# A two-layer transformer on one core: the last attention group with the first half's gate and up products between its steps

## The chip, the cores and the metric

One core of a Trainium2 chip runs one program. The metric is the device time of an execution in microseconds (us). TensorE (PE) multiplies, and its weight loads have a row of their own (PEld); VectorE (DVE), ScalarE (ACT) and GpSimd (POOL) work on elements; SyncE (SP) issues most transfers. Each engine takes its instructions in the order in which the program gives them, and waits at each for the counters (semaphores) that it names.

## What is computed

Two layers over 1024 tokens of width 256. Each normalises its input and adds an attention and a feed-forward part, both fed by the same normalised input:

```python
xn = _layernorm(x)
x = x + _L0_attn_ref(xn, wq, wk, wv, wo) + _L0_ffn_ref(xn, lut, gate_idx, up_idx, down_idx)
xn = _layernorm(x)
x = x + _L1_attn_ref(xn, w_q, w_k, w_v, w_o) + _L1_ffn_ref(xn, ...)
```

The case lies in layer 0. Its attention is causal, with 16 heads of 128 in 4 groups that share keys and values. Its feed-forward weights are indices into a table of 16 numbers:

```python
w = lut[idx]                                   # for gate, up and down
h = silu(x @ w_gate.T) * (x @ w_up.T)          # 688 wide
return h @ w_down.T
```

Layer 1 has 16 heads of 16, a shared feed-forward part and 8 experts of which each token takes 2.

## The kernel before

All of layer 0's fp32 numbers are multiplied as a large and a small part (`..h`, `..l`, fp32r): `mm3` makes three products, large by large, large by small, small by large. The large part is a copy by ScalarE, the small one a subtraction by VectorE (GpSimd for loaded weights).

The attention runs over the four groups g = 0 to 3. A group is a list of steps, written out by hand as a text (`EVEN` for groups 0 and 2, `ODD` for 1 and 3), and every engine walks the same list and does its own share of each step, so that the list sets the order on each engine. Tiles of 128 queries are numbered i (or u) = 0 to 7, tiles of keys j = 0 to i, and the steps are:

- `Sih`: score unit of tile i from head h on (1, 2 or 4 heads), products by TensorE into banks 0 and 1 or 2 and 3 of PSUM, in turn. A unit waits until the unit two before it has its exponentials. `Mih` is its minimum (VectorE, `nmin`), `Eih` its exponentials (ScalarE, `prob`, with sums). The last unit is S73, the one before it S72.
- `Ru`: reciprocal of the sums (VectorE). For tiles 4 to 7 SyncE sends it through HBM and back to all partitions.
- `Tuj`: block (u, j) of the probabilities transposed by TensorE (four heads, line 1593) into bank 4 or 5, its large part `pth` (ScalarE, line 988) and small part `ptl` (VectorE, line 1227). A transposition waits for the `ptl` of the one two before it.
- `Vuj`: weighing of the values by block (u, j), three products (`pth,vh`, `ptl,vh`, `pth,vl`). After Vuu VectorE normalises (`on`, lines 1240 and 1243) and GpSimd splits (`oh`, `ol`, lines 773 and 775).
- `Ou`: output projection of tile u, 12 products with `oh`, `ol`, and VectorE's addition to `acc`.
- `I`, `B`, `L`: the table of layer 0's feed-forward. A quarter of the indices belongs to each group. `B` (ScalarE, `from_on`, line 947) makes a mask, `L` (VectorE, COPY_PREDICATED, line 1177) writes the entries that it selects into `w0` (named `w` in the rows); 30 of each per group, `B` at most three ahead of `L`.
- `P`, `N`: projections of the next group's queries and keys, and of values.

In group 3 there is nothing left to project, and four of the `P` steps become `W0` to `W3`: a quarter of the gate and up weights each is split into `w0h` (ScalarE, line 928) and `w0l` (VectorE, line 1202), after the group's last exponentials. The gate and up weights come from the indices of groups 0 to 2, the down weights from those of groups 2 and 3.

Behind group 3 stands the feed-forward of layer 0. Two more parts of weights (the down ones) are split. The gate and up products run in two halves of 512 tokens and six units of 128 columns, n = 0 to 5 and 6 to 11: 12 products of 512 columns per unit (6 for the last, which packs 48 gate and 48 up columns), into banks 0 and 1 or 2 and 3 in turn. Then Silu (ScalarE, `act0`, line 1015), the product with up (VectorE, `hid0`, line 1285), and the parts `hid0h` (line 1009) and `hid0l` (line 1274). Unit 0 waits for all four parts of the weights. O7 stands behind unit 1. Then come the down products of the half (`w0h,hid0h` in the rows), which wait for the `hid0l` of their unit. After the first half's, VectorE normalises the first four tiles for layer 1 while the second half runs.

SyncE loads the router and layer 1's weights once `acc` has O7, and GpSimd splits them (lines 801 and 803).

## Time and profile before

| | us |
|---|---|
| median of 3 runs | 725.36 (722.22 to 728.01) |
| the profiled execution | 724.73 |
| its span, first to last instruction | 723.0 |
| PE busy | 677.5 (94%) |
| DVE busy | 544.1 (75%) |
| ACT busy | 454.9 (63%) |
| POOL busy | 205.9 (28%) |

The chain that ended last runs 78% over PE, 10% over DVE and 4% over ACT. The mean granted clock of TensorE is 0.986 of its full 2.4 GHz. Group 3 of the first attention begins at about 333 us in the span and the down products of the first half at about 445. A row of the timeline has the start, the length, the engine, the line, the operation and `out<-in`; in brackets stands the idle time of the engine before it and what ended it. A PE row's end is modelled, since products are pipelined: its pace is read from start to start.

### The profile page before, as it was taken

The page shows a single profiled execution, that of the slowest core. Times are in us where ns is not written, and L with a number is a line of the kernel's source. Part 1 is how long each engine was busy: PE and PEld are TensorE (multiplying, and loading weights), DVE is VectorE, ACT ScalarE, POOL GpSimd, SP SyncE. Part 2 cuts the span into 40 slices and gives each one's busy share as a digit, 9 for nine tenths or more (in the row PEclk, how much of TensorE's full clock was granted, in tenths as well). Part 3 has the DMA queues.
Part 4 walks back from the last instruction along what each step waited for, and adds up shares of the span by engine and source line. Part 5 has one row for each costly group of instructions (what it writes and reads, how often), then busy time and mean ns, then how long its engine had stood idle before and what let it go on. Part 6 is the DMA issues. An engine that isn't in the chain of part 4 may idle for free.

```text
span 723.0 us, 11614 instructions
## 1 busy us (share of the span) xinstructions
PE 677.5 (94%) x4228; PEld 497.6 (69%) x4232; DVE 544.1 (75%) x946; ACT 454.9 (63%) x907; POOL 205.9 (28%) x233
## 2 busy tenths in 40 slices
PE   7999999999999999999999769999898898989896
PEld 4788888788888888887888658787644433333225
DVE  6588888798987788887989874668588787778203
ACT  2687676787776877767877753437432454666673
POOL 4223120452313231213312115617164411211120
PEclk9999999999999999999999999999999999999799
DMA  5200101100101101000001007104999000000001
GB/s 192 89 1 1 30 16 52 60 2 15 30 1 52 61 1 31 16 16 0 3 16 30 1 16 206 29 1 119 221 201 157 5 1 2 1 3 1 2 0 59
DMA packets 18712, 31.45 MB, mean 43 GB/s; under 512 B 4392, under 2 KB 9512, under 8 KB 18528
## 3 DMA queue, kind: packets, MB, share of 16 engines
q1 hardware_dynamic: 18224, 28.35, 15.8%
q0 software_dynamic: 432, 2.36, 1.6%
q8 instruction: 34, 0.56, 0.3%
q14 instruction: 22, 0.18, 0.1%
HBM read 28.72 MB, written 4.24 MB: 46 GB/s over the span
## 4 chain that ended last, share of the span: by engine, by line
PE 78%; DVE 10%; ACT 4%; issue 3%; DMA 2%; POOL 2%; SPq 1%; POOLq 0%; DVEq 0%; ACTq 0%
PE ps L1476 67%; PE ps L1593 9%; DVE low L1363 3%; POOL xhid L858 2%; DMA qs<-rows 1%; ACT pt L1099 1%; ACT prob L974 1%; DVE w L1177 1%; DVE xn L1146 1%; DVE stats L1128 1%; DVE xhid L1421 1%; DVE acc L1269 1%; SPq L716 1%; DMA share<-shares 1%; DMA acc<-x 1%
## 5 line engine op out<-in xcount | busy, mean ns | idle before, releaser
L988 ACT ACTIVATE pth<-ps 128x512 fp32r<-128x512 f32 x144 | 84.4, 598 | 59.3 <-PE ps L1593 43.2
L1363 DVE TENSOR_REDUCE low<-ps 128x1 f32<-128x512 f32 (+3 forms) x192 | 96.0, 550 | 20.5 <-PE ps L1476 20.3
L1099 ACT ACTIVATE pt<-ps 128x512 f32<-128x512 f32 (+3 forms) x192 | 81.4, 497 | 45.3 <-PE ps L1476 44.5
L1227 DVE TENSOR_TENSOR ptl<-ps,pth 128x512 fp32r<-128x512 f32 x144 | 96.6, 682 | 16.2 <-ACT pth L988 15.8
L773 POOL CAST oh<-on 128x512 fp32r<-128x512 f32 x32 | 24.2, 757 | 287.6 <-DVE on L1243 180.6
L1216 DVE TENSOR_REDUCE nmin<-ps 128x1 f32<-128x640 f32 (+6 forms) x88 | 89.9, 1021 | 17.7 <-PE ps L1476 16.9
L974 ACT ACTIVATE prob<-ps,nmin 128x128 f32<-128x128 f32 (+7 forms) x128 | 94.1, 744 | 11.8 <-DVE nmin L1216 11.6
L1177 DVE COPY_PREDICATED w<-from_on,lut_sb 128x544 f32<-128x544 int16 x120 | 101.2, 881 | 0.1
L947 ACT ACTIVATE from_on<-idxb,below 128x544 bf16<-128x544 bf16 x120 | 84.9, 744 | 3.8 <-DVE w L1177 3.7
L1593 PE MATMUL ps<-ident,prob 128*128 128x128 f32 x576 | 83.6, 274 | 3.7 <-DVE ptl L1227 3.7
L1593 PEld LDWEIGHTS ps<-ident,prob 128*128 128x128 f32 x576 | 66.6, 141 | 12.3 <-DVE ptl L1227 4.4
L1476 PE MATMUL ps<-qs,ks 99*128 99x512 bf16 (+3 forms) x192 | 59.3, 338 | 10.5 <-DMA qs<-rows 6.2
L1476 PE MATMUL ps<-kh,qh 128*128 128x512 f32 (+4 forms) x192 | 61.8, 376 | 2.8 <-ACT prob L974 2.7
L1476 PE MATMUL ps<-pth,vh 128*128 128x512 f32 x144 | 64.2, 446 | 0.0
L1476 PE MATMUL ps<-ks,qs 96*128 96x512 bf16 (+3 forms) x192 | 58.1, 331 | 5.3 <-DVE low L1363 4.9
L1476 PEld LDWEIGHTS ps<-qs,ks 99*128 99x128 bf16 x192 | 17.5, 98 | 59.7 <-ACT pt L1099 33.8
L1476 PE MATMUL ps<-ptl,vh 128*128 128x512 f32 x144 | 57.3, 398 | 0.0
L1476 PE MATMUL ps<-pth,vl 128*128 128x512 f32 x144 | 57.1, 397 | 0.0
L1476 PE MATMUL ps<-kh,ql 128*128 128x512 f32 (+4 forms) x192 | 55.3, 342 | 0.0
L1476 PE MATMUL ps<-kl,qh 128*128 128x512 f32 (+4 forms) x192 | 55.1, 341 | 0.0
L870 POOL TENSOR_SCALAR_AFFINE_SELECT pt<-pt 128x512 f32<-128x512 f32 x32 | 20.3, 634 | 119.3 <-ACT pt L1099 119.2
L1476 PE MATMUL ps<-maskb,identb 128*128 128x128 bf16 (+2 forms) x236 | 53.6, 230 | 0.0
(222 smaller groups left out, 1542.5 us busy)
## 6 DMA issues: line engine op xcount, KB each, us to landing
rbc<-sums SPq DMA_DIRECT2D x16, 256.0 KB, 4.2
qs<-scratch SPq DMA_DIRECT2D x24, 128.0 KB, 9.3
ks<-scratch SPq DMA_DIRECT2D x24, 128.0 KB, 10.5
wq_st<-wqk SPq DMA_DIRECT2D x4, 640.0 KB, 6.0
idx_st<-idx SPq DMA_DIRECT2D x4, 544.0 KB, 4.5
wo_st<-wo SPq DMA_DIRECT2D x4, 512.0 KB, 3.6
share<-shares SPq DMA_DIRECT2D x4, 512.0 KB, 7.5
acc<-x SPq DMA_DIRECT2D x2, 512.0 KB, 4.5
```

The costliest lines, as they stand in the source:

```text
L773: pool.tensor_copy(oh[:, u % 2, :], on[:]).then_inc(osplit, 1)
L870: pool.affine_select(out=slots, in_=slots, compare_op=ALU.is_ge, fill=0.0, base=0, pattern=[[0, HG], [1, P]], channel_multiplier=-1).then_ ...
L947: act.activation(from_on[:, n % MASKS, :], idxb[:, cols], ACT.Relu, bias=below[:, j:j + 1]).then_inc(s_mask, 1)
L974: ins = act.activation(probabilities(i, h), unit_scores(i, h0)[:, k, :, :], ACT.Exp, scale=-1.0, bias=nmin[:, i % 2, h:h + 1], accum_out=s ...
L988: act.activation(pth[:, b % PT_RING, :], src, ACT.Copy).then_inc(tr_h, 1)
L1099: act.activation(pt1[:, n % PT1_RING, 0:q1 - q0], ps[:, n % AHEAD, 0:q1 - q0], ACT.Exp, scale=-1.0).then_inc(b_e, 1)
L1177: dve.copy_predicated(piece, from_on[:, n % MASKS, :].bitcast(I16), lut_sb[:, j:j + 1].broadcast_to([P, PIECE // 2])).then_inc(s_piece, 1)
L1216: dve.tensor_reduce(nmin[:, i % 2, h:h + n], unit_scores(i, h), AX_XY, ALU.min).then_inc(nm, 1)
L1227: dve.tensor_tensor(ptl[:, b % PT_RING, :], ps[:, T_BANK + ENTRY_NO[key] % 2, :], f32(pth[:, b % PT_RING, :]), ALU.subtract).then_inc(tr_l, 1)
L1363: dve.tensor_reduce(dst, ps[:, bank:bank + -(-width // BANK), :].rearrange("p b n -> p (b n)")[:, 0:width], AX_X, ALU.min).then_inc(a_min, 1)
L1476: return pe.matmul(out_, l, r, start=first, stop=last, skip_group_check=True, **kw)
L1593: ins = pe.transpose(o, src, ident[:])
```

## The change

Group 3 gets a list of its own, `LAST`. It holds the steps of the attention in another order, the parts of the weights as `W0` to `W7`, and `F0` to `F5`: the gate and up units of the first half. F0, F1 and F2 stand between T66 and V77, F3 and F4 behind V77, and F5 behind O7, which is an ordinary step again. Per engine, the end of the list reads from S73 on (TensorE): T65 V63 T66 F0 V64 V65 T70 T71 V66 F1 T72 T73 V70 O5 V71 T74 V72 T75 F2 T76 V73 V74 T77 O6 V75 V76 V77 F3 F4 O7 F5. VectorE has, from the minimum M73 on: T65 L L T66 L F0 L L T70 T71 V66 L F1 T72 T73 L L L O5 T74 L T75 R7 L F2 T76 W3 T77 L O6 L L W4 V77 W5 W6 W7 F3 F4 O7 F5. ScalarE has from E73 on: F0 B B T70 T71 B B F1 T72 T73 B B T74 B T75 B B F2 T76 W3 T77 W4 B B W5 W6 W7 F3 F4 F5. W0, W1 and W2 stand further ahead, between tiles 5 and 7.

To make that possible, the gate and up weights are laid out by unit: parts 0 to 5 are 512 columns each (256 the last), one per unit, and parts 6 and 7 the down weights, 768 each. A unit waits for its own part only. Units 0 and 1 wait for the exponentials that free their banks, the later ones as before for the `hid0` two before. Parts 0 to 5 no longer wait for the group's last exponentials, only for the look-ups of groups 0 to 2. Some tiles have changed their places in SBUF: `act0` and `hid0` now lie where `kh` and `kl` lie, the parts of `hid0` (one tile now, `hid0p`) where `qh` and `vh` lie, and the last two of them wait for the last weighing. The down products of the first half wait for all eight parts and for the last addition to `acc`.

```diff
+W0_PARTS = IT0 + 2
+LAST = """
...
+V71 B T74 B V72 L T75 B B R7 L F2 T76 W3 V73 V74 T77 L O6 V75 L L W4 B B V76 V77 W5 W6 W7 F3 F4
+O7 F5
+"""
-STEPS = [attention_steps(EVEN), attention_steps(ODD)]
+STEPS = [attention_steps(EVEN), attention_steps(ODD), attention_steps(LAST)]
...
-    if g < G - 1:
-        return STEPS[g % PAIR]
-    kept = [st for st in STEPS[g % PAIR] if st[0] != "P" or st[1] in (0, 2, 4, 6)]
-    return [("W", st[1] // 2) if st[0] == "P" else st for st in kept]
+    return STEPS[g % PAIR if g < G - 1 else PAIR]
...
-            return slice(n * GATE_UP // 4, (n + 1) * GATE_UP // 4) if n < 4 else slice(
-                GATE_UP + (n - 4) * IT0 * D // 2, GATE_UP + (n - 3) * IT0 * D // 2)
+            if n < IT0:
+                return slice(n * 2 * KT * P, min((n + 1) * 2 * KT * P, GATE_UP))
+            return slice(GATE_UP + (n - IT0) * IT0 * D // 2, GATE_UP + (n - IT0 + 1) * IT0 * D // 2)
...
-            sp.wait_ge(w0_l, 6)
+            sp.wait_ge(w0_l, W0_PARTS)
...
             def large_weights(n):
+                act.wait_ge(s_piece, (G - 1 if n < IT0 else G) * LOOK_UPS)
...
+            def gate(n):
+
+                it, r = n % IT0, rows0(n % IT0)
+                act.wait_ge(m0_gu, n + 1)
+                act.activation(act0[up_rows(r), n % 2, :], ps[gate_rows(r), 2 * (n % 2), :],
+                               ACT.Silu).then_inc(m0_act, 1)
+                if it > 0:
+                    if n == IT0 - 1:
+                        act.wait_ge(pvb, G * BLOCKS)
+                    hidden_parts(n - 1, m0_hid, hid0h, hid0, P, m0_h, it - 1)
+                if it == IT0 - 1:
+                    hidden_parts(n, m0_hid, hid0h, hid0, r, m0_h, it)
...
-                        act.wait_ge(ex, G * len(SCORES))
                         large_weights(st[1])
+                    elif st[0] == "F":
+                        gate(st[1])
...
+            def gated(n):
+
+                it, r = n % IT0, rows0(n % IT0)
+                dve.wait_ge(m0_act, n + 1)
+                if n >= 2:
+                    dve.wait_ge(m0_l, n - 1)
+                up = ps[up_rows(r), 2 * (n % 2) + (r == P), :]
+                dve.tensor_tensor(hid0[0:r, n % 2, :], up, act0[up_rows(r), n % 2, :],
+                                  ALU.mult).then_inc(m0_hid, 1)
+                if it > 0:
+                    small_part(n - 1, it - 1, P, m0_h, hid0l, hid0, hid0h, m0_l)
+                if it == IT0 - 1:
+                    small_part(n, it, r, m0_h, hid0l, hid0, hid0h, m0_l)
...
+            def gate_up(n):
+
+                half, it = divmod(n, IT0)
+                pe.wait_ge(w0_l, it + 1)
+                if n < 2:
+                    pe.wait_ge(ex, G * len(SCORES) - 1 + n)
+                else:
+                    pe.wait_ge(m0_hid, n - 1)
+                for which in range(2 if it < IT0 - 1 else 1):
+                    o = ps[:, 2 * (n % 2) + which, :]
+                    for kt in range(KT):
+                        w, cols = w0_tile(which, kt, it), half_cols(half)
+                        ins = mm3(o, w0h[:, w], w0l[:, w], xh[:, kt, cols], xl[:, kt, cols],
+                                  kt == 0, kt == KT - 1)
+                ins.then_inc(m0_gu, 1)
...
-                    elif st[0] == "O" and (g, st[1]) != (G - 1, TT - 1):
+                    elif st[0] == "O":
                         output_projection(g, st[1])
+                    elif st[0] == "F":
+                        gate_up(st[1])
...
-            pe.wait_ge(w0_l, 4)
             for half in range(HALVES):
...
-                pe.wait_ge(w0_l, 6)
-                if half > 0:
+                if half == 0:
+                    pe.wait_ge(w0_l, W0_PARTS)
+                    pe.wait_ge(ya, G * TT + 1)
+                else:
                     pe.wait_ge(m0_add, 2 * half)
```

On TensorE, the order before at the end of group 3: the last weighing V77 (first three rows), and behind it the first products of gate and up unit 0.

```order
L1476 MATMUL ps<-pth,vh 128x512
L1476 MATMUL ps<-ptl,vh 128x512
L1476 MATMUL ps<-pth,vl 128x512
L1476 MATMUL ps<-xh,w0h 128x512
L1476 MATMUL ps<-xl,w0h 128x512
L1476 MATMUL ps<-xh,w0l 128x512
```

In the changed program that unit stands behind the transposition T66 (second transposition below), with T65 and the weighing V63 ahead of it.

```order
L1611 MATMUL ps<-ident,prob 128x128 x4
L1494 MATMUL ps<-pth,vh 128x512
L1494 MATMUL ps<-ptl,vh 128x512
L1494 MATMUL ps<-pth,vl 128x512
L1611 MATMUL ps<-ident,prob 128x128 x4
L1494 MATMUL ps<-xh,w0h 128x512
L1494 MATMUL ps<-xl,w0h 128x512
L1494 MATMUL ps<-xh,w0l 128x512
```

Unit 0 has moved from behind the last weighing to a place ahead of the weighing V64, 11 weighings and 8 transpositions earlier.

On VectorE, the order before from the blocks T65 and T66 (first row) to T72 and T73 (last row): look-ups are on `w_67`, `on` is V66, and the rows of line 1202 are W0 and W1.

```order
L1227 TENSOR_TENSOR ptl<-ps,pth 128x512 x2
L1177 COPY_PREDICATED w_67<-from_on,lut_sb 128x544
L1251 TENSOR_TENSOR acc<-ps,acc 128x256
L1177 COPY_PREDICATED w_67<-from_on,lut_sb 128x544 x2
L1243 TENSOR_TENSOR on<-ps,rbc 128x512
L1177 COPY_PREDICATED w_67<-from_on,lut_sb 128x544 x2
L1227 TENSOR_TENSOR ptl<-ps,pth 128x512 x2
L1202 TENSOR_TENSOR w0l<-w_67,w0h 128x704 x2
L1227 TENSOR_TENSOR ptl<-ps,pth 128x512 x2
```

In the changed program the same stretch, from T66 (first row) to T72 and T73 and the look-ups behind them, has the products with up (`hid_101`) of units 0 and 1 in it, and the small part of unit 0 (`hid0p`).

```order
L1266 TENSOR_TENSOR ptl<-ps,pth 128x512
L1194 COPY_PREDICATED w_67<-from_on,lut_sb 128x544
L1234 TENSOR_TENSOR hid_101<-ps,act_100 128x512
L1194 COPY_PREDICATED w_67<-from_on,lut_sb 128x544 x2
L1266 TENSOR_TENSOR ptl<-ps,pth 128x512 x2
L1282 TENSOR_TENSOR on<-ps,rbc 128x512
L1194 COPY_PREDICATED w_67<-from_on,lut_sb 128x544
L1234 TENSOR_TENSOR hid_101<-ps,act_100 128x512
L1224 TENSOR_TENSOR hid0p<-hid_101,hid0p 128x512
L1266 TENSOR_TENSOR ptl<-ps,pth 128x512 x2
L1194 COPY_PREDICATED w_67<-from_on,lut_sb 128x544 x3
L1290 TENSOR_TENSOR acc<-ps,acc 128x256
```

Between T66 and T70 there stood five look-ups, an addition and `on`; now there stand three look-ups and the product of unit 0. The weights' parts have left this stretch.

On VectorE, the order before behind group 3's last weighing blocks: the addition of O6, `on` of unit 7, and then look-ups and the last weights' parts ahead of the first products with up.

```order
L1251 TENSOR_TENSOR acc<-ps,acc 128x256
L1243 TENSOR_TENSOR on<-ps,rbc 128x512
L1177 COPY_PREDICATED w_67<-from_on,lut_sb 128x544 x3
L1202 TENSOR_TENSOR w0l<-w_67,w0h 128x704
L1177 COPY_PREDICATED w_67<-from_on,lut_sb 128x544 x2
L1202 TENSOR_TENSOR w0l<-w_67,w0h 128x768 x2
L1285 TENSOR_TENSOR hid_103<-ps,act_102 128x512 x2
```

In the changed program the same place, from the look-up ahead of O6's addition to unit 4.

```order
L1194 COPY_PREDICATED w_67<-from_on,lut_sb 128x544
L1290 TENSOR_TENSOR acc<-ps,acc 128x256
L1194 COPY_PREDICATED w_67<-from_on,lut_sb 128x544 x2
L1219 TENSOR_TENSOR w0l<-w_67,w0h 128x512
L1282 TENSOR_TENSOR on<-ps,rbc 128x512
L1219 TENSOR_TENSOR w0l<-w_67,w0h 128x256
L1219 TENSOR_TENSOR w0l<-w_67,w0h 128x768 x2
L1234 TENSOR_TENSOR hid_101<-ps,act_100 128x512
L1224 TENSOR_TENSOR hid0p<-hid_101,hid0p 128x512
L1234 TENSOR_TENSOR hid_101<-ps,act_100 128x512
L1224 TENSOR_TENSOR hid0p<-hid_101,hid0p 128x512
L1290 TENSOR_TENSOR acc<-ps,acc 128x256
```

The look-ups stand ahead of `on` now, and three parts of the weights behind it.

## Rows read from the trace of the kernel before

**Rows 1.** Busy us (instructions) of each engine by stretch; granted clock, DMA share, GB/s.

```profile
345.00:400.00 55.00, 55.00 (x349) 46.45 (x348) 50.76 (x74) 41.66 (x79) 11.54 (x11) 1.00 0.08 16
400.00:421.80 21.80, 18.05 (x102) 14.89 (x100) 17.55 (x27) 16.37 (x28) 2.68 (x2) 0.92 0.04 13
421.80:427.20 5.40, 0.00 (x1) 0.01 (x1) 5.32 (x6) 1.50 (x2) 2.67 (x2) 0.97 0.00 0
427.20:445.30 18.10, 18.10 (x78) 14.82 (x79) 8.35 (x13) 7.79 (x12) 3.56 (x8) 0.91 0.41 117
```

**Rows 2.** TensorE in order of time: start, us, line, operands [idle before, releaser].

```profile
337.34 0.41 PE L1476 MATMUL ps<-kh,qh 128*128 128x384 f32 x1 [0.87 <-ACT prob L974]
...
395.51 0.23 PE L1476 MATMUL ps<-maskb,identb 128*128 128x128 bf16 x1
...
409.01 1.57 PE L1593 MATMUL ps<-ident,prob 128*128 128x128 f32 x8 [2.76 <-DVE ptl L1227]
...
415.79 0.66 PE L1593 MATMUL ps<-ident,prob 128*128 128x128 f32 x4 [0.98 <-DVE ptl L1227]
...
427.20 0.80 PE L1476 MATMUL ps<-xh,w0h 128*128 128x512 f32 x1 [5.41 <-DVE w0l L1202]
```

**Rows 3.** Instructions that use `w0h`: times in ns, first and last start.

```profile
L1476 PE MATMUL ps<-w0h,hid0h x48: 277/283/383, 445.5 to 480.5; 128*128 128x256 f32 x40, 48*128 48x256 f32 x8
```

**Rows 4.** VectorE in order of time, ahead of TensorE's wait at 409.0.

```profile
404.25 1.45 DVE L1177 COPY_PREDICATED w<-from_on,lut_sb 128x544 f32<-128x544 int16 x2
405.58 1.07 DVE L1243 TENSOR_TENSOR on<-ps,rbc 128x512 f32<-128x512 f32 x1
406.56 1.83 DVE L1177 COPY_PREDICATED w<-from_on,lut_sb 128x544 f32<-128x544 int16 x2
408.29 1.27 DVE L1227 TENSOR_TENSOR ptl<-ps,pth 128x512 fp32r<-128x512 f32 x2
```

**Rows 5.** TensorE in order of time, behind the wait at 427.2.

```profile
429.49 0.63 PE L1476 MATMUL ps<-xh,w0l 128*128 128x512 f32 x1
429.92 0.57 PE L1476 MATMUL ps<-xh,w0h 128*128 128x512 f32 x1
...
430.56 0.39 PE L1476 MATMUL ps<-xh,w0l 128*128 128x512 f32 x1
430.79 0.39 PE L1476 MATMUL ps<-xh,w0h 128*128 128x512 f32 x1
```

**Rows 6.** The page's costliest groups: busy us, mean ns of one, idle before.

```profile
L988 ACT ACTIVATE pth<-ps 128x512 fp32r<-128x512 f32 x144 | 84.4, 598 | 59.3 <-PE ps L1593 43.2
...
L1227 DVE TENSOR_TENSOR ptl<-ps,pth 128x512 fp32r<-128x512 f32 x144 | 96.6, 682 | 16.2 <-ACT pth L988 15.8
```

**Rows 7.** Instructions that use `hid`: ns min/median/max; idle before them until Silu.

```profile
L1009 ACT ACTIVATE hid0h<-hid x12: 621/630/633, 435.0 to 473.6; 128x512 fp32r<-128x512 f32 x10, 48x512 fp32r<-48x512 f32 x2
L1274 DVE TENSOR_TENSOR hid0l<-hid,hid0h x12: 674/684/1237, 435.7 to 474.3; 128x512 fp32r<-128x512 f32 x10, 48x512 fp32r<-48x512 f32 x2
...
  ACT act L1015: 13.9, 8
```

**Rows 8.** GpSimd in order of time: the parts `oh` and `ol`.

```profile
394.19 0.61 POOL L773 CAST oh<-on 128x512 fp32r<-128x512 f32 x1 [12.33 <-DVE on L1243]
...
423.00 1.04 POOL L773 CAST oh<-on 128x512 fp32r<-128x512 f32 x1 [13.51 <-DVE on L1243]
424.12 1.63 POOL L775 TENSOR_TENSOR ol<-on,oh 128x512 fp32r<-128x512 f32 x1
```

**Rows 9.** ScalarE in order of time: the table load for Silu.

```profile
430.10 1.28 ACT L1015 ACT_TABLE_LOAD   x1
```

**Rows 10.** SyncE, GpSimd, TensorE by time: loads, last split, first use.

```profile
436.76 0.33 SPq L668 DMA_DIRECT2D rt_st<-router  x1
...
460.68 0.73 POOL L803 TENSOR_TENSOR w1o_l<-w_st,w1o_h 128x256 fp32r<-128x256 f32 x1
...
480.94 0.50 PE L1476 MATMUL ps<-xh,w_h 128*128 128x512 f32 x1
```

More of the change, by code:

```diff
@@ L131 @@
 """
+LAST = """
+M00 I M10 R0 S00 S10 S20 E00 E10 M20 T01 T00 R1 E20 B M22 S22
+T10 E22 V00 R2 S30 B M30 T12 L T11 B S32 M32 L L E30 V10 T20 T21 V11 O0 M40 M41 S40
+E32 T23 T22 L E40 S41 B V20 V21 E41 M42 S42 B L R3 T30 M43 T31 L B E42 E43 S43
+O1 V22 T32 B B B M50 S50 S51 T34 M51 E50 L T33 V30 M52 V31 V32 T40 S52
+O2 R4 E51 E52 V33 L T41 T42 M53 M60 W0 R5 E53 S53
+S60 T43 T44 W1 V40 V41 E60 V42 M61 S61 T50 L L V43 V44 B B S62
+E61 M62 T51 T52 M63 E62 L O3 S63 V50 T53 B T54 L M70 V51 V52 E63 S70
+B T55 V53 B L T60 S71 B V54 L V55 E70 T61 T62 R6 M71 L S72
+B O4 B M72 E71 T63 T64 W2 E72 L V60 V61 V62 S73
+M73 T65 L B L V63 T66 L B E73 F0 L V64 B B L V65 T70 T71 B B V66 L F1 T72 T73 V70 L L L B O5
+V71 B T74 B V72 L T75 B B R7 L F2 T76 W3 V73 V74 T77 L O6 V75 L L W4 B B V76 V77 W5 W6 W7 F3 F4
+O7 F5
+"""
 def attention_steps(text):
@@ L248, in two_layers @@
         wv_l = ra.tile("wv_l", [P, KT, PAIR * P], F32R)
+        ql = ra.tile("ql", [P, HG, T], F32R)
         wo_st = ra.tile("wo_st", [P, HG, D], F32)
@@ L265, in two_layers @@
         rm = Region(rest_at)
-        hid0h = rm.tile("hid0h", [P, IT0, BANK], F32R)
-        hid0l = rm.tile("hid0l", [P, IT0, BANK], F32R)
         act0 = rm.tile("act0", [P, 2, BANK], F32)
         hid0 = rm.tile("hid0", [P, 2, BANK], F32)
+        hid0p = rm.tile("hid0p", [P, IT0, 2, BANK], F32R)
+        hid0h, hid0l = hid0p[:, :, 0, :], hid0p[:, :, 1, :]
         assert rm.at - rest_at >= 4 * T * SIZE[F32]
@@ L1000, in _ @@
                 group(g)
-            act.wait_ge(s_piece, G * LOOK_UPS)
-            for n in range(4, 6):
-                large_weights(n)
-            def hidden_parts(n, ready, large, hidden_, r, signal, it):
-                act.wait_ge(ready, n + 1)
-                act.activation(large[0:r, it, :], hidden_[0:r, n % 2, :], ACT.Copy).then_inc(signal, 1)
-            for n in range(HALVES * IT0):
-                it, r = n % IT0, rows0(n % IT0)
-                act.wait_ge(m0_gu, n + 1)
-                act.activation(act0[up_rows(r), n % 2, :], ps[gate_rows(r), 2 * (n % 2), :],
-                               ACT.Silu).then_inc(m0_act, 1)
-                if it > 0:
-                    hidden_parts(n - 1, m0_hid, hid0h, hid0, P, m0_h, it - 1)
-                if it == IT0 - 1:
-                    hidden_parts(n, m0_hid, hid0h, hid0, r, m0_h, it)
+            for n in range(IT0, HALVES * IT0):
+                gate(n)
                 if n == IT0:
@@ L1260, in _ @@
                 group(g)
-            for n in range(4, 6):
-                small_weights(n)
             def add_pair(pair, ready, signal):
@@ L1296, in _ @@
                         transposed(1, 0)
-                small_part(n, it, r, m0_h, hid0l, hid0, hid0h, m0_l)
                 for pair in range(2 * half, 2 * half + 2):
@@ L1633, in _ @@
                 group(g)
-            def w0_tile(which, kt, it):
-                at = kt * IT0 * P if which == 0 else KT * IT0 * P + kt * (IT0 - 1) * P
-                return slice(at + it * P, at + (it + 1) * P)
-            pe.wait_ge(w0_l, 4)
             for half in range(HALVES):
-                for it in range(IT0):
-                    n = half * IT0 + it
-                    if n >= 2:
-                        pe.wait_ge(m0_hid, n - 1)
-                    for which in range(2 if it < IT0 - 1 else 1):
-                        o = ps[:, 2 * (n % 2) + which, :]
-                        for kt in range(KT):
-                            w, cols = w0_tile(which, kt, it), half_cols(half)
-                            ins = mm3(o, w0h[:, w], w0l[:, w], xh[:, kt, cols], xl[:, kt, cols],
-                                      kt == 0, kt == KT - 1)
-                    ins.then_inc(m0_gu, 1)
-                    if n == 1:
-                        output_projection(G - 1, TT - 1)
+                for n in range(half * IT0, 2 * half * IT0):
+                    gate_up(n)
                     if n == IT0 + LN_AT:
                         transpose_input(1, 0)
-                pe.wait_ge(w0_l, 6)
-                if half > 0:
+                if half == 0:
+                    pe.wait_ge(w0_l, W0_PARTS)
+                    pe.wait_ge(ya, G * TT + 1)
+                else:
                     pe.wait_ge(m0_add, 2 * half)
@@ L1927, in packed @@
         return np.concatenate([gate[:, :full], last], axis=1), up[:, :full]
-    gate_up = [tiles(w).reshape(P, -1)
-               for w in packed(a["L0_ffn_gate_idx"].T, a["L0_ffn_up_idx"].T, INTER0)]
+    gate0, up0 = (tiles(w) for w in packed(a["L0_ffn_gate_idx"].T, a["L0_ffn_up_idx"].T, INTER0))
+    gate_up = [w[:, kt, it * P:(it + 1) * P]
+               for it in range(IT0) for w in (gate0, up0)[:2 if it < IT0 - 1 else 1] for kt in range(KT)]
     down = tiles(pad(a["L0_ffn_down_idx"], IT0 * P).T).reshape(P, IT0 * D)
```

34 lines of the change are left out of this document (15 added, 19 removed).

## The prediction

> **What bounds the kernel now.** I read the table by stretch of the last group of the first attention and of the gate and up products behind it [rows 1]. Between 345 and 400 us TensorE is busy all 55.00 us at granted clock 1.00 and VectorE 50.76 us: TensorE is the bound, VectorE next. That ends at 400: TensorE is busy only 18.05 of 21.80 us, then stands for 5.40 us, and then works 18.10 us without a gap at granted clock 0.91. Next I read TensorE's own waits [rows 2]: 0.87 us at 337.3 for the first exponentials, 2.76 at 409.0 and 0.98 at 415.8 for `ptl`, 5.41 at 427.2 for `w0l`. The first down product starts at 445.5 [rows 3]; all that comes later follows from it, so the case is decided by how early the down products can start.
>
> Why TensorE waits is seen on VectorE [rows 4]. Ahead of the two `ptl` at 408.29, the halves that TensorE's next transpositions need, stand two look-ups, the normalisation `on` and two more look-ups, from 404.25 to 408.3. At the end it is the same: group 3's look-ups stand ahead of the last `w0l` of the gate and up weights, and product 0 waits for all four parts.
>
> **What the waits cost at the lower clock.** Behind the 5.41 us wait, products of the same 512 columns start 0.43 us apart, and further on 0.23 us apart [rows 5]: 1.2 and 2.4 GHz. The mean granted clock gives the loss: 8% of 21.80 us is 1.74, and 9% of 18.10 us is 1.63, 3.37 us together [rows 1].
>
> **What the change removes, at most.** The gaps from 400 to 427.2 are 3.75 + 5.40 = 9.15 us [rows 1]; with 3.37 us of clock that is 12.5 us. The products are the same 66 in number for the first half, so nothing of TensorE's work goes away, and 12.5 us can be had only if TensorE never stands between score unit (7,3) and the down products. The 0.87 us at 337.3 stays: the order still asks for the third score unit ahead of anything else that TensorE could do. `E10` no longer stands behind a look-up mask on ScalarE, which may save some 0.2 us there; I count nothing for it.
>
> **Does TensorE stand in the new order?** I followed the queues, from the end of score unit (7,2) as time 0. Durations: a full gate-up unit is 12 products at 0.23 = 2.8 us and the last one 1.4 [rows 5]; a weighing is three, 0.7; a transposition of a block 0.4 (1.57 us for eight at the lower clock, half of that at the full one, with a start [rows 2]); an output projection is 12 products of 256 columns, 1.4 (half the columns of a gate-up unit); score unit (7,3) is 1.5. ScalarE's `pth` and VectorE's `ptl` are 0.60 and 0.68 [rows 6], some 0.1 less from start to start; a look-up is 0.73, half of 1.45 [rows 4], its mask on ScalarE is taken like it, `hid0h` is 0.63 and `hid0l` 0.68 [rows 7], and `hid` and Silu, of the same width, are taken like these; a part of 512 columns of weights I take at 0.6 on either engine, like the other copies of that width.
>
> TensorE: O4, T63, T64, V60 to V62 and S73 end at 5.9, T66 at 7.5, F0 at 10.3, F1 at 16.1, F2 at 24.2, V77 at 30.0, F3 at 32.8, F4 at 35.6, O7 at 37.0, F5 at 38.4. Its waits against what VectorE and ScalarE deliver: T70 at 11.7 needs E73, done at 10.0; V70 at 17.0 needs `on` of unit 6, done at 16.4; T74 at 19.8 needs `ptl` of T72, done at 19.1; T76 at 24.2 needs T74's, done at 23.0; V77 at 29.3 needs T77's, done at 28.5; F4 at 32.8 needs weight part 4, done at 31.7; F5 at 37.0 needs `hid` 3, done at 35.6. Nowhere does TensorE wait, but the slack is 0.6 to 1.7 us, and VectorE works without a break from 12 to 32. The margin is gone at one place: O7 at 35.6 needs GpSimd's `oh` and `ol` of unit 7, which start when VectorE ends `on` at 32.75 and take 1.04 + 1.63 us [rows 8], to 35.5.
>
> The walk gives 38.4 us from the end of (7,2) to the first down product. Before, that unit's last product started at 395.51 [rows 2] and the down products began at 445.5 [rows 3]: 49.9, with the product's own length. Output projection O4 has moved behind the unit, so like for like the new stretch is 37.0, and the gain by the walk is 12.9, which agrees with the 12.5 of gaps and clock within its rounding.
>
> **What comes back.** (1) O7 and the down products' new wait for the last addition to `acc`. VectorE's low parts of weights 5 to 7 now run beside `oh` and `ol`. Beside GpSimd `hid0l` took up to 1.24 us instead of 0.68 [rows 7], two look-ups 1.83 instead of 1.45 [rows 4], and `oh` 1.04 instead of 0.61 [rows 8]. From below this costs nothing, from above the three parts (some 2.2 us) at the ratio 1.24 to 0.68, 1.8 us more. I take 0.8, since `oh` and `ol` are already at their slow durations. The Trainium skill (SBUF — State Buffer, Who interferes with whom) has a stricter rule: a VectorE instruction with two inputs in SBUF and a GpSimd instruction that reads SBUF exclude each other for their whole length. By that rule `ol` could stand behind a whole part of 768 columns, and by this estimate the time would be 714.1 us. (2) ScalarE's table load for Silu, 1.28 us [rows 9], moves between E73 and F0's Silu. It ends at 11.3, the Silu at 11.9; before, it lay while TensorE made product 0; here it reaches 1 us beyond F0's end, and the slack behind it takes that. I count nothing. The Trainium skill (ScalarE: Activation LUTs, What ACT_TABLE_LOAD costs) puts a switch at about 2.66 us with a drain. By that, T70's copy would come 1.4 us later, all of VectorE's later work with it, and the time would be some 714.6 us. (3) Weights are split in eight parts instead of six, two instructions more on each of two engines, hidden as walked; uncovered, some 0.1 us each. (4) Router, w1 and the shared weights are loaded when `acc` has its last addition. Before, they were issued at 436.76, 8.7 us ahead of the down products, and GpSimd's splits ended at 461.4, 24.6 us later; they were first needed at 480.94 [rows 10]. Now they start with the down products at about 433 and end at 458, when the need comes at 469. Hidden; but they lie fully beside the layer normalisation of the first half, and I take 0.2 us for that (nothing from below; from above 0.6, what one `hid0l` lost beside GpSimd [rows 7]).
>
> **Sum.** Against the profiled execution, 724.73 us (span 723.0; the median of the runs is 725.36, 0.6 above): −12.5 + 0.8 + 0.2 = −11.5, so 713.2 us.
>
> **Rivals.** (A) VectorE becomes the bound. In the walk its work from S73 to V77 is 23.6 us in a stretch of 25.3, against TensorE's 24.0. If its instructions run 10% longer than I took them, as look-ups beside GpSimd do, `on` of unit 7 comes 2.4 us later; O7 then waits 2.3, and a wait of 2.8 us was followed by some 1.7 us of lower clock [rows 1, 2]. That gives back 2.3 to 4.0 more: 715.5 to 717.2. For it: VectorE was already at 50.76 of 55 us. Against it: all the earlier waits have 0.6 us or more to spare. (B) The order does not do what it says: two more waits like that at 409.0, 2.76 + 1.7 us each, 8.9 us given back: 722, no change to be measured. It would need `ptl` to come 3.5 us later than walked at two places. (C) Slower: the handshake moves into the attention. VectorE is in order, and `hid` waits for the Silu, which waits for TensorE's unit; before, VectorE idled 13.9 us in 8 waits for the Silu [rows 7], 1.74 each. If each of six units stopped VectorE so long with `ptl` queued behind it, TensorE would lose 10.4 us, and with two falls of the clock 3.4 more: 13.8 against 12.5, plus 1.0 of the rest, 727. It decides from 12.5 us on. Against it: VectorE reaches F0's `hid` 0.8 us ahead of the Silu and those of F1 and F2 after it, because look-ups stand in between.
>
> **How the numbers follow.** My forecast (711 to 715.5) has a chance of 0.60, A 0.23, B 0.12, C 0.05. The range takes in, at one end, the case that nothing comes back and 0.2 is saved at the start (712.0), less 2.5 us, about what the runs before lie off their median (722.22 to 728.01); at the other end A with the upper bounds of (1) and (4), 717.2 + 1.0 + 0.4: 709.5 to 719.0. About 1% is what a measurement of this kernel can tell from no change, here 718.1 and 732.6. Faster by over 1%: forecast, and A but for its upper end, 0.81; within 1%: the rest of A, B and most of C, 0.16; slower 0.03.
>
> **What would show it.** Right: TensorE has no wait over 1 us between 340 and the down products, its granted clock there is 1.00, the first down product starts at 433 to 434, and the only waits left are ahead of O7 or the down products. (A) is shown by waits for `ptl`, `on` or `ol` of 1 to 3 us in front of T74 to T77 or O7; (B) by waits near 3 us with the clock below 1; (C) by VectorE idle for the Silu ahead of `hid` 0 to 2. A first down product before 431 or after 437 would make the sum wrong, and so would a second half that is longer than before by over 1 us.

## The result, and the profile after

| | before | after |
|---|---|---|
| median of 4 runs each, in one comparison | 723.79 (720.84 to 728.01) | 715.22 (712.92 to 717.3) |
| ratio to before, 95% interval | | 0.9876 (0.9833 to 0.992) |
| the profiled execution | 724.73 | 715.46 |
| its span | 723.0 | 713.7 |
| first to last down product of the first feed-forward | 445.5 to 480.5 | 434.1 to 470.7 |

The change makes the kernel faster by 1.2%: 9.3 us between the two profiled executions, 2.2 us less than the 11.5 of the sum, and 8.6 us between the medians. 715.2 lies in the range and in the forecast's own range (711 to 715.5), near its upper end.

The table by stretch of the changed kernel, columns as in [rows 1]:

```profile
345.00:400.00 55.00, 55.00 (x347) 46.80 (x346) 49.36 (x73) 42.44 (x82) 11.28 (x12) 1.00 0.08 16
400.00:434.10 34.10, 33.27 (x182) 27.47 (x181) 30.67 (x47) 24.89 (x42) 7.08 (x5) 1.00 0.03 9
```

From 345 us to the first down product TensorE is now idle 0.83 us, and the granted clock is 1.00; the stretches of 21.80, 5.40 and 18.10 us at 0.92, 0.97 and 0.91 of [rows 1] have become one of 34.10. TensorE's own waits from 333 us to the end of the second half's units (start, us, operands, and in brackets the idle time and its releaser):

```profile
337.44 0.41 PE L1494 MATMUL ps<-kh,qh 128*128 128x384 f32 x1 [0.88 <-ACT prob L1008]
...
431.17 0.38 PE L1494 MATMUL ps<-wo_h,oh 128*128 128x256 f32 x1 [0.82 <-POOL ol L790]
...
452.14 0.33 PE L1509 MATMUL ps<-ident,xn 128*128 128x128 f32 x1 [0.48 <-DVE xn L1163]
452.95 0.73 PE L1509 MATMUL ps<-ident,xn 128*128 128x128 f32 x2 [0.49 <-DVE xn L1163]
454.16 0.77 PE L1509 MATMUL ps<-ident,xn 128*128 128x128 f32 x5 [0.48 <-DVE xn L1163]
```

The waits of 2.76, 0.98 and 5.41 us of [rows 2] are gone. What is left in group 3 is one of 0.82 us ahead of O7. Then there are three behind the first half, for the layer normalisation. The instructions that use `w0h`, as in [rows 3]:

```profile
L1494 PE MATMUL ps<-w0h,hid0p x96: 275/283/383, 434.1 to 470.7; 128*128 128x256 f32 x80, 48*128 48x256 f32 x16
```

The first down product comes 445.5 − 434.1 = 11.4 us earlier, the last only 480.5 − 470.7 = 9.8: 1.6 us go in between. From the last down product to the end of the span it takes 242.5 us before and 243.0 after.

**O7's wait.** VectorE and GpSimd at the end of group 3, rows as in [rows 4, 8]:

```profile
425.61 1.10 DVE L1282 TENSOR_TENSOR on<-ps,rbc 128x512 f32<-128x512 f32 x1
426.60 2.19 DVE L1219 TENSOR_TENSOR w0l<-w,w0h 128x256 fp32r<-128x256 f32 x3
```
```profile
426.78 2.48 POOL L788 CAST oh<-on 128x512 fp32r<-128x512 f32 x1 [13.60 <-DVE on L1282]
429.34 1.78 POOL L790 TENSOR_TENSOR ol<-on,oh 128x512 fp32r<-128x512 f32 x1
```

`on` is done at 426.71, `oh` starts at once and takes 2.48 us, where [rows 8] have 0.61 and 1.04. Its end, 429.26, is 0.47 us behind the end of VectorE's three subtractions W5 to W7 (426.60 + 2.19 = 428.79): nearly all of its work came after them.

**The layer normalisation.** VectorE and GpSimd in the second half:

```profile
449.84 0.61 DVE L1158 TENSOR_TENSOR ln<-ln 128x4 f32<-128x4 f32 x1
450.48 0.31 DVE L1159 TENSOR_TENSOR ln<-ln 128x4 f32<-128x4 f32 x1
450.82 0.17 DVE L1160 TENSOR_SCALAR ln<-ln 128x4 f32<-128x4 f32 x1
451.03 0.59 DVE L1161 TENSOR_TENSOR ln<-ln 128x4 f32<-128x4 f32 x1
451.65 2.45 DVE L1163 TENSOR_SCALAR xn<-acc,mv,ln 128x256 f32<-128x256 f32 x4
```
```profile
449.69 0.74 POOL L818 TENSOR_TENSOR sh_l<-sh_st,sh_h 128x256 fp32r<-128x256 f32 x1
450.37 0.40 POOL L816 CAST sh_h<-sh_st 128x256 fp32r<-128x256 f32 x1
450.85 0.74 POOL L818 TENSOR_TENSOR sh_l<-sh_st,sh_h 128x256 fp32r<-128x256 f32 x1
```

The first of VectorE's instructions on four numbers ends at 450.45, GpSimd's subtraction at 450.43; the second at 450.79, GpSimd's copy at 450.77; the fourth at 451.62, the next subtraction at 451.59. Each ends when GpSimd's ends. Before, the first two took 0.18 and 0.16 us, for GpSimd's last split ([rows 10], 460.68 + 0.73) ended at 461.41, just as they came:

```profile
461.25 0.18 DVE L1141 TENSOR_TENSOR ln<-ln 128x4 f32<-128x4 f32 x1
461.47 0.16 DVE L1142 TENSOR_TENSOR ln<-ln 128x4 f32<-128x4 f32 x1
```

The Trainium skill (SBUF — State Buffer, Who interferes with whom) says that VectorE and GpSimd contend only for a shared pair of ports, which is locked exclusively, and that a VectorE instruction with two inputs in SBUF contends with a GpSimd instruction that reads SBUF. These two places agree with it, in both directions: 2.48 us for GpSimd, 0.61 for VectorE.

### The profile page after: what moved, and what is told of

The parts are those of the page before. It is cut to its first block, busy times and chain, and to the rows that moved or that the text cites. A ratio compares the mean times of both kernels' runs of the same rounds, so it can differ in the third digit from the quotient of the medians.

```text
span 713.7 us, 11635 instructions
## 1 busy us (share of the span) xinstructions
PE 674.2 (94%) x4232; PEld 495.6 (69%) x4232; DVE 542.4 (76%) x948; ACT 454.8 (64%) x909; POOL 206.7 (29%) x233
## 4 chain that ended last, share of the span: by engine, by line
PE 78%; DVE 10%; ACT 4%; issue 3%; POOL 3%; DMA 2%; SPq 1%; POOLq 0%; DVEq 0%; ACTq 0%
PE ps L1494 67%; PE ps L1611 10%; DVE low L1381 3%; POOL xhid L873 2%; ACT pt L1116 1%; DMA qs<-rows 1%; DVE xhid L1439 1%; DVE xn L1163 1%; ACT prob L1008 1%; DVE stats L1145 1%; DVE acc L1305 1%; SPq L731 1%; DMA acc<-x 1%; PE ps L1780 0%; PE ps L1509 0%
## 5 line engine op out<-in xcount | busy, mean ns | idle before, releaser
L788 POOL CAST oh<-on 128x512 fp32r<-128x512 f32 x32 | 26.2, 818 | 291.9 <-DVE on L1282 184.5
L1008 ACT ACTIVATE prob<-ps,nmin 128x128 f32<-128x128 f32 (+7 forms) x128 | 94.2, 746 | 12.7 <-DVE nmin L1255 12.5
L1194 DVE COPY_PREDICATED w<-from_on,lut_sb 128x544 f32<-128x544 int16 x120 | 98.5, 857 | 0.1
L1611 PE MATMUL ps<-ident,prob 128*128 128x128 f32 x576 | 82.0, 273 | 0.0
L1494 PEld LDWEIGHTS ps<-qs,ks 99*128 99x128 bf16 x192 | 17.4, 97 | 57.6 <-ACT pt L1116 35.2
```

The costliest lines, as they stand in the source:

```text
L788: pool.tensor_copy(oh[:, u % 2, :], on[:]).then_inc(osplit, 1)
L1008: ins = act.activation(probabilities(i, h), unit_scores(i, h0)[:, k, :, :], ACT.Exp, scale=-1.0, bias=nmin[:, i % 2, h:h + 1], accum_out=s ...
L1194: dve.copy_predicated(piece, from_on[:, n % MASKS, :].bitcast(I16), lut_sb[:, j:j + 1].broadcast_to([P, PIECE // 2])).then_inc(s_piece, 1)
L1494: return pe.matmul(out_, l, r, start=first, stop=last, skip_group_check=True, **kw)
L1611: ins = pe.transpose(o, src, ident[:])
```

## The experiments

Theory 1: the gain is TensorE's gaps and the clock that they cost; what came back of it is GpSimd and VectorE stopping each other, at O7 and in the normalisation. The rivals stand in each expectation. The total moves by several us from execution to execution behind 500 us, so each verdict rests on the places of the down products as well. All times are us.

| kernel | first, last down product | median | ratio to before, 95% interval |
|---|---|---|---|
| units behind V77, new order | 438.5, 476.8 | 719.99 | 0.9896 (0.9844 to 0.9948) |
| old order, weights by unit | 445.2, 480.4 | 724.08 | 0.9977 (0.9938 to 1.0017) |
| the same, units among the last look-ups | 438.5, 475.1 | 719.9 | 0.9913 (0.9875 to 0.9952) |
| W5 to W7 behind F3 | 433.2, 471.3 | 715.64 | 0.9856 (0.9798 to 0.9915) |
| GpSimd pauses | 434.1, 468.6 | 710.66 | 0.9842 (0.9761 to 0.9923) |
| transpositions behind unit 9 | 433.6, 473.2 | 715.98 | 0.9889 (0.9847 to 0.9932) |
| both, five rounds | 433.1, 467.6 | 712.02 | 0.9814 (0.9783 to 0.9844) |
| the changed kernel, five rounds | 434.1, 470.4 | 714.72 | 0.9854 (0.9825 to 0.9882) |

### The changed kernel again

> The changed kernel again, beside the variants. The profiled execution of it took 715.46 us: first down product at 434.1, last at 470.7, the end of the span at 713.7. If these are the work of the order of instructions and not of one execution, the first and last down products come within 0.3 us of these places again, with a wait of about 0.8 us ahead of O7, `oh` of 2.5 us, and three short subtractions and products of the layer normalisation at 0.6, 0.3 and 0.6 us. If the longer second half (36.6 us against 35.0 before) was an accident, it comes back to about 35.

Median 714.81, ratio 0.9831 (0.9781 to 0.9881). Down products from 433.9 to 470.6, a wait of 0.81 ahead of O7, `oh` 2.48, and the three short instructions 0.64, 0.31 and 0.58: not the chance of one execution.

### The three units behind the attention

The edits of a list of steps are shown as cuts: a few words around each place, the rest of the line unchanged.

```diff
-E73 F0 L V64
+E73 L V64
...
-V66 L F1 T72
+V66 L T72
...
-R7 L F2 T76
+R7 L T76
...
-V76 V77 W5 W6 W7 F3 F4
+V76 V77 W5 W6 W7 F0 F1 F2 F3 F4
```

> The order `LAST` with F0, F1 and F2 taken out of the attention and put behind V77 and W7, everything else as changed (weights by unit, O7 ahead of F5). Theory 1 (the gain is TensorE's gaps, which the three units fill): the 8.4 us of products come behind V77, and in the attention TensorE waits again, since between (7,3) and V77 it then has some 15 us of work against some 17.5 of VectorE's; two to four waits of 0.5 to 3 us for `ptl` or `on`, the granted clock below 1.00 in the stretch, the first down product at 436.5 to 439.5 instead of 434.1, and 717.5 to 721 us. Rival (the gain is in the weights being ready by unit and in the new order of the attention; where the units stand does not matter): first down product within 1 us of 434.1, 715 to 716.5 us.

First down product 438.5, 4.4 later than in the changed kernel. TensorE's waits:

```profile
404.79 1.07 PE L1611 MATMUL ps<-ident,prob 128*128 128x128 f32 x8 [0.80 <-ACT prob L1008]
407.48 1.25 PE L1611 MATMUL ps<-ident,prob 128*128 128x128 f32 x8 [0.94 <-DVE ptl L1266]
409.17 0.47 PE L1494 MATMUL ps<-pth,vh 128*128 128x512 f32 x1 [0.43 <-DVE on L1282]
414.49 0.66 PE L1611 MATMUL ps<-ident,prob 128*128 128x128 f32 x4 [0.68 <-DVE ptl L1266]
427.18 0.47 PE L1494 MATMUL ps<-xh,w0h 128*128 128x512 f32 x1 [1.06 <-DVE hid L1234]
```

Theory 1 holds on the waits, which sum to 3.91, and on the time. It fails on the clock, which stayed at 1.00 from 400 us to the down products; none of these waits is longer than 1.06. Counted from start to start each is some 0.2 us longer than its bracket says (1.23 for the last), which makes up most of what the brackets lack of the 4.4. The new order of the attention without the units in it leaves gaps; the units fill them.

### The layout of the weights alone

Group 3 walks `ODD` again, with the parts of the weights and the units where the list has projections (the others, P3 among them, drop out):

```diff
-T71 P0 P1 P2 T72
+T71 W0 W1 W2 T72
...
-P4 P5 L T76
+W3 L T76
...
-L B P6 B P7 P8 L B L P9 O7
+L B W4 B W5 L B L W6 W7 F0 F1 O7 F2 F3 F4 F5
```

> Group 3 walks the old order `ODD` again, with the weights in parts by unit that no longer wait for the last exponentials (W0 W1 W2 behind T71, W3 behind T75, W4 W5 among the last look-ups, W6 W7 behind them), and F0 F1 O7 F2 F3 F4 F5 behind V77. That is the layout alone. Theory 1: F0 and F1 fill the old wait of 5.41 us at 427.2, F2 waits for `hid` of F0, which stands behind the last look-ups and W6, W7 (some 1 us); the waits of 2.76 and 0.98 us at 409 and 415.8 stay, with their lower clock. First down product at 439 to 441.5 against 445.5 before, 719 to 722 us. Rival (all units can start early once the weights are there, the order gives nothing): 434 to 436, 715 to 717.5 us.

445.2: both missed. TensorE's waits:

```profile
409.04 1.25 PE L1617 MATMUL ps<-ident,prob 128*128 128x128 f32 x8 [2.77 <-DVE ptl L1272]
...
415.79 0.66 PE L1617 MATMUL ps<-ident,prob 128*128 128x128 f32 x4 [0.97 <-DVE ptl L1272]
...
433.11 0.77 PE L1500 MATMUL ps<-xh,w0h 128*128 128x512 f32 x1 [4.28 <-DVE hid L1240]
```

F0, F1 and O7 run at once behind V77, and then TensorE stands 4.28 us for F0's `hid`, with the clock at 0.80 behind it. I had put 1 us there. With the weights there, TensorE lacked VectorE's product, which still stood behind look-ups and the last parts; the old wait of 5.41 only moved on. ScalarE had its share in it: its copies of W6 and W7 waited for the look-ups too, and the table load and the Silu stood behind them, so that VectorE waited 0.81 us for the Silu. So the units were put between these, nothing else changed:

```diff
-V75 V76 V77 L L
-L B W4 B W5 L B L W6 W7 F0 F1 O7 F2 F3 F4 F5
+V75 V76 V77 F0 L L
+L B W4 B F1 O7 W5 L B F2 L W6 F3 W7 F4 F5
```

> The run with the old order `ODD` and weights by unit, changed only behind V77: the units stand between the last look-ups instead of behind them (V77 F0 L L L B W4 B F1 O7 W5 L B F2 L W6 F3 W7 F4 F5). Theory 1 (what counts is that VectorE's products with up do not stand behind its remaining look-ups when TensorE has run out): the wait of 4.28 us ahead of F2 and its lower clock go, some 1.0 us or less is left there, the waits of 2.77 and 0.97 us inside the attention and their clock stay; first down product at 438.5 to 440.5 against 445.2, and 718 to 720.5 us. Rival (VectorE has more work left behind V77 than TensorE, so that mixing only moves the wait): first down product at 443 or later, 722 us or more.

438.5, as expected: 6.7 us for the places of the units and parts behind V77 alone. The waits inside the attention stay, at 409.12 (2.77) and 415.85 (1.13). With the next 4.4 us, down to 434.1, the 11.4 are divided: 0.3 for the layout, 6.7 for what stands on VectorE behind V77, 4.4 for the order and the units inside the attention.

### O7's wait

```diff
-V76 V77 W5 W6 W7 F3 F4
+V76 V77 F3 W5 W6 W7 F4
```

> W5, W6 and W7 moved from ahead of F3 to behind it, on ScalarE and VectorE. Theory 1 (GpSimd's `oh` stood 2.48 us because three subtractions of VectorE with both inputs in SBUF ran back to back beside it): `oh` takes 0.5 to 1.1 us, `ol` ends near 428.5 instead of 431.1, O7 does not wait, the first down product comes 0.8 us earlier, at 433.3, and the time falls by 0.5 to 0.9 us. Rival A (VectorE is the bound at the end of group 3, so O7 waits because all of VectorE's work is late): `on` of unit 7 does not move, the moved parts now stand ahead of F4's `hid`, and F5 or the down products wait 0.5 to 2 us for `hid` 3 or W7; the time is the same or up to 1.5 us longer.

GpSimd's rows at that place:

```profile
426.65 0.61 POOL L788 CAST oh<-on 128x512 fp32r<-128x512 f32 x1 [13.58 <-DVE on L1282]
427.34 1.30 POOL L790 TENSOR_TENSOR ol<-on,oh 128x512 fp32r<-128x512 f32 x1
```

`oh` takes 0.61 instead of 2.48, O7 does not wait, the first down product comes at 433.2. Theory 1 holds and rival A falls: VectorE's work is the same in amount. The time did not follow (715.64): the first transposition of the normalised tiles waited 0.90 us now, and behind it the clock fell:

```profile
447.00:453.50 6.50, 4.77 (x20) 3.12 (x18) 5.99 (x17) 3.22 (x6) 6.10 (x12) 0.97 0.59 122
453.50:460.00 6.50, 6.29 (x24) 5.26 (x25) 5.24 (x9) 3.80 (x7) 5.92 (x9) 0.77 0.00 0
```

0.23 of 6.50 us is 1.5 us, so the last down product came at 471.3, later than in the changed kernel. The run with the units behind V77 shows the same, 0.76 from 456 to 463 us behind a first wait of 0.73; in the changed kernel, with 0.48, the clock stays at 1.00.

### The layer normalisation

```diff
             pool.wait_ge(s_sh, 16)
+            pool.wait_ge(s_xn, TT + TT // 2)
             for n in range(SH_PIECES):
```

> The changed kernel, but GpSimd waits for the first half's normalised tiles (`xn`, tile 3) between the six pieces of layer 1's projections and the eight pieces behind them; loads stay where they are. Theory 1 (in the changed kernel GpSimd's splits lie over the whole layer normalisation, and VectorE's three short two-input instructions and `xn` wait for each of them): the short instructions take 0.16 us each instead of 0.6, 0.3 and 0.6, `xn` about 2.0 instead of 2.45, TensorE's waits ahead of the transpositions of `xn` shrink from 1.45 us in sum to at most 0.5, first to last down product 35.0 to 35.3 us instead of 36.6, and the time is 1.2 to 1.6 us below that of the changed kernel. Rival (the transfers of layer 1's weights, which move at 170 to 262 GB/s in the same stretch, or chance): these instructions stay long and the second half stays at 36.6.

VectorE's rows, and the down products:

```profile
449.88 0.16 DVE L1159 TENSOR_TENSOR ln<-ln 128x4 f32<-128x4 f32 x1
450.08 0.17 DVE L1160 TENSOR_TENSOR ln<-ln 128x4 f32<-128x4 f32 x1
450.28 0.17 DVE L1161 TENSOR_SCALAR ln<-ln 128x4 f32<-128x4 f32 x1
450.48 0.16 DVE L1162 TENSOR_TENSOR ln<-ln 128x4 f32<-128x4 f32 x1
450.68 1.38 DVE L1164 TENSOR_SCALAR xn<-acc,mv,ln 128x256 f32<-128x256 f32 x4
```
```profile
L1495 PE MATMUL ps<-w0h,hid0p x96: 275/283/383, 434.1 to 468.6; 128*128 128x256 f32 x80, 48*128 48x256 f32 x16
```

Theory 1 holds, and by more than expected: no wait for `xn` is left, the half takes 34.5 us, and `xn` 1.38 (in the kernel before, at 2.21, GpSimd's additions of `xn` to `acc` fell beside it). The transfers stayed where they were. So the 1.6 us were GpSimd's. The last down product comes 2.1 earlier; the 710.66 of four runs is more than that, and its profiled execution needed only 239.0 us from there to the end, against 243.0 in the changed kernel. The ratio to before, 0.9842, doesn't tell it from the changed kernel (0.9876, 0.9831 and 0.9854 in three comparisons): here the down products are the evidence, not the total.

```diff
-        LN_AT = 2
+        LN_AT = 3
```

> The changed kernel with the transpositions of the first half's normalised tiles behind unit 9 instead of unit 8, on all engines; GpSimd as in the changed kernel. Theory 1 (TensorE loses 1.45 us there only because `xn` is late for the place where it is asked for): the unit in between is 2.8 us of products, more than the delay, so there is no wait for `xn`, first to last down product 34.6 to 35.2 us, and the time is 1.2 to 2.0 us below that of the changed kernel, with the short instructions of the normalisation as long as before. Rival (VectorE and ScalarE are late for the later units too): the wait moves to `hid` 7 or 8 or to the down products, and 0.5 us or less is gained.

The rival: the wait grew and moved, and the second half took 39.6 us where theory 1 had at most 35.2, with a clock of 0.72 from 455 to 461.

```profile
455.04 0.48 PE L1494 MATMUL ps<-xh,w0h 128*128 128x512 f32 x1 [3.79 <-DVE hid L1234]
```

Unit 9 needs `hid` 7, which stands behind `xn` on VectorE, so asking later for the transpositions buys nothing: in the changed kernel the transpositions lie inside the same wait. It is VectorE's chain that TensorE waits for, wherever it asks.

This run has the changed kernel's order at the end of group 3, and yet there the meeting of VectorE and GpSimd went the other way:

```profile
426.93 3.67 DVE L1219 TENSOR_TENSOR w0l<-w,w0h 128x256 fp32r<-128x256 f32 x3
```
```profile
427.08 0.74 POOL L788 CAST oh<-on 128x512 fp32r<-128x512 f32 x1 [14.03 <-DVE on L1282]
```

`oh` took 0.74 us and VectorE's three parts 3.67 instead of 2.19. O7 did not wait; the addition to `acc` ended at 433.53, and the first down product came at 433.6. The run with the units behind V77, with the same steps from V77 to W7, shows it too (`oh` 0.74, the parts 3.66). In both, VectorE had waited ahead of `on` for the reciprocals to come back through HBM (0.33 and 0.40 us), which it did not in the three executions of the changed kernel. That this decides which of the two engines pays is not shown.

### How much room VectorE has

Two more instructions on VectorE, ahead of the look-up in front of F1's `hid`:

```diff
+                if (g, n) == (G - 1, 21):
+                    for k in range(2):
+                        dve.tensor_reduce(spent[:, k:k + 1], f32(xh[:, 0:KT, 0:BANK // 2]), AX_XY, ALU.min)
```

> The changed kernel with two more instructions on VectorE, minima over 512 numbers of `xh` into a small tile that nobody reads, some 0.65 us each, ahead of the look-up in front of F1's `hid`. It measures how far VectorE is from being the bound between F0 and T74. By the walk of the prediction T74 had 0.7 us of slack: then 1.3 us more on VectorE cost TensorE 0.6, and the first down product comes at 434.6. By the trace of the changed kernel there is none left (T74 starts 0.17 us behind the product ahead of it, `hid0p` having waited for GpSimd's `ol` for 1.1 us): then the whole 1.3 us come out, a wait of 1.2 to 1.4 us for `ptl` ahead of T74, and the first down product at 435.2 to 435.5. If VectorE were far from the bound, nothing changes.

Between the two. All of group 3's end stands 1.75 us earlier in this execution, so F0's first product (400.15) is the mark: from there T74 came 13.30 us later (12.48 in the changed kernel), the first down product 32.95 (32.2).

```profile
413.45 0.65 PE L1615 MATMUL ps<-ident,prob 128*128 128x128 f32 x4 [0.95 <-DVE ptl L1270]
```

The two instructions took 1.27 us, but VectorE was only 0.81 later at T72's `ptl`, since now the look-up behind them fell beside GpSimd's `ol` (1.59 us) and `hid0p` no longer did (0.68); TensorE was 0.82 later at T74. All of VectorE's delay came out on TensorE: there is no room at T74.

```diff
-V63 T66 L B E73 F0 L V64
+V63 T66 B E73 F0 L L V64
...
-V66 L F1 T72
+V66 F1 L T72
...
-R7 L F2 T76
+R7 F2 L T76
```

> The changed kernel with the look-up that stands ahead of the product with up of F0, of F1 and of F2 moved behind it, nothing else. It tests the cover that keeps the handshake (rival C of the prediction) small: with the look-up ahead, VectorE waits 1.03 us for the Silu of F0 and not at all for those of F1 and F2. Theory 1: VectorE then waits 1.7 to 1.9 us for F0, 0 to 0.4 for F1 and 0.4 to 0.7 for F2; since it has no slack at T74, TensorE loses 0.6 to 1.3 us there, and the first down product comes at 434.7 to 435.5. Rival (there is room for the handshake anyway): first down product within 0.3 us of 434.0.

VectorE waited 1.70 us for F0's Silu, 0 for F1's, 0.45 for F2's:

```profile
406.38 0.69 DVE L1234 TENSOR_TENSOR hid<-ps,act 128x512 f32<-128x512 f32 x1 [1.70 <-ACT act L955]
...
420.23 0.69 DVE L1234 TENSOR_TENSOR hid<-ps,act 128x512 f32<-128x512 f32 x1 [0.45 <-ACT act L955]
```

TensorE stood 0.53 at T74 and 1.39 at O7 (0.82 with the look-ups ahead); first down product 435.3, 1.2 later, as theory 1 said. The look-ups ahead of `hid` are what hides the handshake.

### Both repairs

> W5 to W7 behind F3 and GpSimd's pause of the run before, together. With W5 to W7 moved alone, O7 no longer waited and the first down product came at 433.2, but the first transposition of the normalised tiles then waited 0.90 us, the granted clock fell to 0.95 between 434 and 471, and the last down product came at 471.3. Theory 1: with the normalisation undisturbed there is no such wait, the clock stays at 1.00, first down product at 433.2, last at 468.2 to 468.6, and the time is 2.0 to 2.6 us below that of the changed kernel. Rival (the second half stays at 36.6 or more whatever GpSimd does): last down product at 469.8 or later, and no more than 0.9 us gained.

Down products from 433.4 to 467.9, as expected, and 714.97 us, which was not: 245.3 us lay behind. The stretch from 500 to 550 us, this run and the next:

```profile
500.00:550.00 50.00, 42.34 (x243) 23.66 (x241) 32.85 (x63) 13.06 (x22) 19.87 (x19) 0.90 1.01 187
```
```profile
500.00:550.00 50.00, 44.34 (x264) 25.30 (x264) 37.95 (x72) 15.18 (x25) 24.38 (x23) 0.97 0.90 192
```

> W5 to W7 behind F3 and GpSimd's pause together, again, in five rounds beside the changed kernel. In its first run the down products ran from 433.4 to 467.9, against 433.9 to 470.6 in the changed kernel beside it, but the stretch from 500 to 550 us had a granted clock of 0.90 there and took the gain back. Theory 1: last down product at 467.7 to 468.3 again; what lies behind is the same program with the same waits and only its clock differs from execution to execution, so that over five rounds the median lies 1.5 to 3.5 us below that of the changed kernel. Rival (a stage that comes 2.7 us earlier meets something behind 500 us that costs as much): the granted clock between 500 and 550 is 0.90 again, and the median is within 1 us of that of the changed kernel.

712.02 (711.02 to 712.57, 5 runs), down products from 433.1 to 467.6.

> The changed kernel, in five rounds beside the others: 714.5 to 716 us, first down product at 433.9 to 434.1, last at 470.6 to 470.8; what differs from execution to execution is the stretch from 500 us on.

714.72 (713.36 to 717.87, 6 runs), beside it. All five runs lie below all six, and the medians differ by 2.7 us, as the last down products do (2.8). The rival falls: the clock at 500 us changes between executions of one kernel (0.90 and 0.97 above; 0.93 and 0.90 in two executions of the changed kernel) and takes nothing back steadily. Over all nine runs of this version the median is 712.1, over the fourteen of the changed kernel 714.8.

## Why the prediction came out as it did

**The bound and the gaps: right.** TensorE has no wait between 340 us and O7 and a granted clock of 1.00 up to the down products, as the walk said. Counted from F0's end (10.3 in the walk; in the trace, the start of the product behind it), F2 ended at 13.9 in the walk and 14.0 in the trace, V77 at 19.7 and 19.8, F4 at 25.3 and 25.4. So the number rests on the mechanism that was forecast. It still gave 2.2 us too much: 0.3 at the first down product, 1.4 in the half behind it, 0.5 behind that.

**The table load (2): right at 0.** It lies where it was put, and the Silu ends at 406.4:

```profile
404.53 1.28 ACT L955 ACT_TABLE_LOAD   x1
```

T70 at 406.16 does not wait, nor does V70. The Trainium skill (ScalarE: Activation LUTs, What ACT_TABLE_LOAD costs) puts a switch at about 2.66 us with a drain. Here the Silu starts 1.29 us behind the load's start, and the measurement decides.

**O7's wait (1): the size nearly, the way not.** I took 0.8; the trace has 0.82, and 1.1 from F4's end to O7's end beyond its own 1.4. I had let `ol` be slow beside VectorE, "since `oh` and `ol` are already at their slow durations". What happened, in all three executions of this kernel, is that `oh` got hardly anywhere until three parts had passed. What I had described, a slow `ol` and a late VectorE, is what the run with the transpositions behind unit 9 shows: `ol` took 1.89 us there and O7 did not wait. So the size that I took holds for one of two outcomes, and that it came out at 0.82 is partly luck. The sentence on the Trainium skill's rule (SBUF — State Buffer, Who interferes with whom) had one part of 768 columns ahead of `ol`; the trace has all three ahead of `oh`. First down product: 445.5 − 12.5 + 0.8 = 433.8 by the sum, 434.1 measured, 0.1 beyond what the prediction named as the sign of being right.

**The margin: too kind.** The walk gave T74 0.7 us. In the changed kernel `hid0p` of F0 fell beside GpSimd's `ol` of unit 6 and took 1.77 us instead of 0.68, and the slack was gone, as the two extra instructions show. Rival A did not occur, but it was nearer than its chance was reasoned from.

```profile
411.95 1.77 DVE L1224 TENSOR_TENSOR hid0p<-hid,hid0p 128x512 fp32r<-128x512 f32 x1
```
```profile
411.88 1.30 POOL L790 TENSOR_TENSOR ol<-on,oh 128x512 fp32r<-128x512 f32 x1
```

**The later loads (4): the term that failed.** I took 0.2 us, 0.6 at most, for GpSimd's splits beside the normalisation, from what one `hid0l` lost. It was 1.6: the chain from the statistics to the last `xn` holds three short instructions and four `xn`, each of which can meet a split, and TensorE waits directly behind it. I had seen the overlap and priced it as one meeting. The prediction's own sign for this, a second half longer by over 1 us, is what the trace shows; with the pause on GpSimd it went.

**The rest**, 0.5 us behind the last down product, can't be told from the clock's changes there: that stretch took 239.0 to 247.1 us over the profiled executions. The range's upper end adds up to 718.6, not 719.0, which matters to nothing here.

**Rivals B and C** did not occur: the trace shows no wait for `ptl` or `on` from F0 to O7, and VectorE's waits for the Silu of F0 to F2 were 1.03, 0 and 0. Taking the look-ups away showed that C's mechanism is there and what covers it.
